# Reordering the last head pair of a fused cross-attention and gated LoRA kernel: units in one round, weights split earlier, residuals moved

## What was changed

It touches the last pair and what follows it.

- TensorE: the order `open, turn, open, pv, turn, open, pv, turn, open, pv, turn, last_out 0 and 1, pv` becomes, for each of the four units, `turn, open, pv`, and then the four `last_out`. The opens come in the order 0, 3, 1, 2.
- The last pair's output weights are loaded into `k_buf`, by a transfer that is issued between the sending and the fetching of the second exchange, and split before the softmax of the last pair. Before, they went through the shared slot of `w_raw` after the split of the previous pair's. The LoRA weights that follow in that slot are asked for earlier.
- GpSimd splits the slot `WV` in pair 1 and no longer behind pair 14.
- VectorE normalises unit 0 ahead of the splits of pair 14's units 0 and 1, and has a new order of copies, splits and residuals.
- The turns of the first four normalised rows use four banks and no longer two.

```diff
--- before.py
+++ after.py
@@ -207,8 +207,13 @@
 
         xn_ps = [score_ps[0], score_ps[1], turn_ps, pv_ps]
 
+        def xf_ps(i):
+
+            return xn_ps[i] if i < G else score_ps[i % 2]
+
         at_last = (ct_hi, ct_lo)
         wo_last = (ct_hi[:, HP, :], ct_lo[:, HP, :])
+        wo_last_raw = k_buf[:, 0:2, :].rearrange("p a n -> p (a n)")
         LAST = NPH - 1
 
         out_banks = [proj_ps[3], score_ps[0], score_ps[1], proj_ps[0], proj_ps[1], proj_ps[2], proj_ps[3], score_ps[0]]
@@ -292,6 +297,7 @@
         block_out, block_in = ([sem(f"block_{n}{t}") for t in range(2)] for n in ("out", "in"))
         pv_done, at_hi_done, at_split = sem("pv_done"), sem("at_hi_done"), sem("at_split")
         out_done, first_share = sem("out_done"), sem("first_share")
+        wo_last_in, wo_last_hi, wo_last_lo = sem("wo_last_in"), sem("wo_last_hi"), sem("wo_last_lo")
 
         resid_done, shift_done = sem("resid_done"), sem("shift_done")
         xf_done, xf_turned, xf_hi_done, xf_lo_done = sem("xf_done"), sem("xf_turned"), sem("xf_hi_done"), sem("xf_lo_done")
@@ -551,9 +557,12 @@
             sp.wait_ge(k_lo, LAST * PRODUCTS)
             load_w(WK, NPH)
             load_w(WQ, NPH)
-            for t in range(2):
-                exchange(LAST - 1, t)
-            refill(WO, LAST)
+            exchange(LAST - 1, 0)
+            send_blocks(LAST - 1, 1)
+            sp.wait_ge(k_sum, LAST)
+            sp.wait_ge(k_post, LAST * KPOSTS)
+            sp.dma_start(wo_last_raw, weights[LAST, WO]).then_inc(wo_last_in, 16)
+            fetch_blocks(LAST - 1, 1)
             for t in range(2):
                 sp.wait_ge(pv_done, (LAST - 1) * UNITS + 2 * t + 2)
                 load_v(LAST, t)
@@ -568,7 +577,8 @@
 
             for i in range(G):
                 load_x_again(i)
-            refill(WO, NPH)
+            sp.wait_ge(w_lo_done[WO], LAST)
+            load_w(WO, NPH)
             for i in range(G, 6):
                 load_x_again(i)
             sp.wait_ge(scores_done, UNITS * NPH)
@@ -781,6 +791,7 @@
             rest_ka(1, 6, 1, 0, 1)
             rest_ks(1, 7, 3)
             rest(WO, 0)
+            rest(WV, 1)
             with pool.Fori(1, LAST - 1) as a:
 
                 pool.wait_ge(probs_done, a * UNITS + UNITS)
@@ -792,14 +803,15 @@
             pool.wait_ge(probs_done, (LAST - 1) * UNITS + UNITS)
             add_mask(LAST)
             k_last_sum(LAST - 1)
-            for k in (WV, WK, WQ):
+            for k in (WK, WQ):
                 rest(k, 1)
+            pool.wait_ge(wo_last_hi, 1)
+            pool.tensor_tensor(wo_last[1], wo_last_raw, wo_last[0].bitcast(F32), ALU.subtract).then_inc(wo_last_lo, 1)
             rest(WO, LAST - 1)
-            rest(WO, LAST, *wo_last)
             for g in range(2):
                 inverse_root(3 + g, slice(g * G, (g + 1) * G), 1)
                 if g == 0:
-                    rest(WO, NPH)
+                    rest(WO, LAST)
 
         @block.scalar
         def _(act):
@@ -1133,6 +1145,8 @@
                 act.wait_ge(w_in[k], 16 * loads)
                 act.activation(w_hi[:, k, :], w_raw[:, k, :], ACT.Copy).then_inc(w_hi_done[k], 1)
 
+            act.wait_ge(wo_last_in, 16)
+            act.activation(wo_last[0], wo_last_raw, ACT.Copy).then_inc(wo_last_hi, 1)
             act.wait_ge(out_done, (LAST - 1) * B)
             lead(WO, LAST - 1)
             exps(LAST, 0)
@@ -1143,7 +1157,6 @@
             lead_at(LAST - 1, 2)
             lead_at(LAST - 1, 3)
             exps(LAST, 3)
-            lead(WO, LAST, wo_last[0])
             lead_at(LAST, 0, at_last[0])
             lead_at(LAST, 1, at_last[0])
             lead_at(LAST, 2, at_last[0])
@@ -1161,7 +1174,7 @@
 
             def lead_xf(i):
                 act.wait_ge(xf_turned, i + 1)
-                act.activation(xt_hi[:, :, i * P:(i + 1) * P], score_ps[i % 2][:, :].rearrange("p (c s) -> p c s", c=C),
+                act.activation(xt_hi[:, :, i * P:(i + 1) * P], xf_ps(i)[:, :].rearrange("p (c s) -> p c s", c=C),
                                ACT.Copy).then_inc(xf_hi_done, 1)
 
             def exp_gap(g):
@@ -1182,7 +1195,7 @@
                 lead_xf(i)
 
             act.wait_ge(first_share, B)
-            lead(WO, NPH)
+            lead(WO, LAST)
             norm_xf(G)
             exp_gap(0)
             for i in range(G + 1, B):
@@ -1581,14 +1594,10 @@
             add_bias(LAST, 0)
             add_bias(LAST, 1)
             add_bias(LAST, 2)
+            normalise(LAST, 0)
             rest_at(LAST - 1, 0)
             rest_at(LAST - 1, 1)
-            add_bias(LAST, 3)
-
-
-            dve.wait_ge(tanh_done, 1)
-
-            dve.wait_ge(acc_done, B * LAST)
+
 
             def residual(i):
 
@@ -1679,28 +1688,32 @@
                 return statistics(i)
 
             def rest_xf(i):
-                rest_xt(i, xf_hi_done, xf_lo_done, score_ps)
-
-            normalise(LAST, 0)
+                dve.wait_ge(xf_hi_done, i + 1)
+                dve.tensor_tensor(xt_lo[:, :, i * P:(i + 1) * P], xf_ps(i)[:, :].rearrange("p (c s) -> p c s", c=C),
+                                  xt_hi[:, :, i * P:(i + 1) * P].bitcast(F32), ALU.subtract).then_inc(xf_lo_done, 1)
+
+            dve.wait_ge(tanh_done, 1)
+            dve.wait_ge(acc_done, B * LAST)
+            copy_turned(LAST, 0)
+            normalise(LAST, 1)
+            add_bias(LAST, 3)
+            copy_turned(LAST, 1)
+            normalise(LAST, 2)
             rest_at(LAST - 1, 2)
+            copy_turned(LAST, 2)
             rest_at(LAST - 1, 3)
-            normalise(LAST, 1)
-            copy_turned(LAST, 0)
-            normalise(LAST, 2)
             normalise(LAST, 3)
-            copy_turned(LAST, 1)
+            copy_turned(LAST, 3)
+            last_rest(0)
+            last_rest(1)
             residual(0)
-            last_rest(0)
-            copy_turned(LAST, 2)
+            last_rest(2)
             residual(1)
-            last_rest(1)
-            residual(2)
-            copy_turned(LAST, 3)
-            last_rest(2)
-            residual(3)
             out_and_statistics(0)
             last_rest(3)
+            residual(2)
             out_and_statistics(1)
+            residual(3)
             out_and_statistics(2)
             ordered(out_and_statistics(3))
             variances(first).then_inc(var_done, 1)
@@ -2136,22 +2149,22 @@
             all_scores(LAST)
             values(LAST - 1)
             pe.wait_ge(w_lo_done[WO], LAST)
+            turn(LAST, 0)
             open_out(0)
-            turn(LAST, 0)
-            open_out(1)
             pv(LAST, 0)
             turn(LAST, 1)
-            open_out(2)
+            open_out(3)
             pv(LAST, 1)
             turn(LAST, 2)
-            open_out(3)
+            open_out(1)
             pv(LAST, 2)
             turn(LAST, 3)
-
-            pe.wait_ge(w_lo_done[WO], NPH)
+            open_out(2)
+            pv(LAST, 3)
+
+            pe.wait_ge(wo_last_lo, 1)
             last_out(0)
             last_out(1)
-            pv(LAST, 3)
             last_out(2)
             last_out(3)
             for b in range(BANKS, B):
@@ -2161,11 +2174,13 @@
             def turn_xf(i):
 
                 pe.wait_ge(xf_done, i + 1)
-                if i >= 2:
+                if i >= G:
 
                     pe.wait_ge(xf_lo_done, i - 1)
+                elif i >= 2:
+                    pe.wait_ge(at_split, NPH * UNITS)
                 for c in range(C):
-                    mm = pe.transpose(score_ps[i % 2][:, c * P:(c + 1) * P], xf[:, i % G, c * P:(c + 1) * P], ident[:, :])
+                    mm = pe.transpose(xf_ps(i)[:, c * P:(c + 1) * P], xf[:, i % G, c * P:(c + 1) * P], ident[:, :])
                 mm.then_inc(xf_turned, 1)
 
             def rows(i):
@@ -2179,7 +2194,7 @@
                     pe.wait_ge(hg_done, G)
                 else:
 
-                    pe.wait_ge(at_split, NPH * UNITS)
+                    pe.wait_ge(xf_lo_done, i // 2 + 3)
                 split_product(lg_ps(i), rows(i), lambda s, c: lg_w[s][:, c, :], C).then_inc(logits_done, 1)
 
             def base(i):
@@ -2259,7 +2274,7 @@
             for i in range(G, B):
                 logits(i)
 
-            pe.wait_ge(w_lo_done[WO], NPH + 1)
+            pe.wait_ge(w_lo_done[WO], NPH)
             lora(0)
             lora(1)
             turn_hg(1)
```

## The computation

```python
x = x + tanh(g_xattn) * xattn(layernorm(x), ctx, mask, bias, ...)
x = x + tanh(g_ffn) * ffn(layernorm(x), ...)

def xattn(hs, kv, mask, bias, ln_w, w_q, w_k, w_v, w_out):
    x = rmsnorm(hs, ln_w)
    h_q, h_k, h_v = (x @ w_q.T), (kv @ w_k.T), (kv @ w_v.T)      # 32 heads of 128
    score = where(mask, einsum('bqhd,bkhd->bhqk', h_q, h_k) + bias, -inf)
    attn = einsum('bhqk,bkhd->bqhd', where(mask, softmax(score), 0), h_v)
    return hs + attn.reshape(b, lq, 4096) @ w_out.T

def ffn(x, base_W, gate_W, lora_A, lora_B):                     # 28 experts, rank 8, top 2
    base, logits = x @ base_W.T, x @ gate_W.T
    gate = softmax over the top two logits, scattered to 28 experts
    h = einsum('nd,erd->ner', x, lora_A) * (gate * 2)[:, :, None]
    return base + einsum('ner,eor->no', h, lora_B)
```

## Baseline

| | |
|---|---|
| median of 3 runs | 828.31 us (827.61 to 829.34) |
| profiled execution | 828.25 us, span 826.5 us, granted clock 1.00 |
| TensorE busy over the span | 816.2 us (99%) |
| TensorE weight loads | 701.6 us (85%) |
| VectorE | 590.3 us (71%) |
| ScalarE | 380.5 us (46%) |
| GpSimd | 430.3 us (52%) |
| TensorE busy, 740 to 750 us | 7.89 of 10.00 us |
| VectorE busy, 740 to 750 us | 9.69 of 10.00 us |
| TensorE busy, 768 to 776 us | 7.10 of 8.00 us |
| chain that ended last | PE 90%, DVE 3%, issue 2%, ACT 1% |

### Profiler output for the unedited kernel

The page is one execution under the profiler, slowest core; times in us unless marked ns, Lnnn a source line. Parts: engine busy times, 40 slices in busy tenths (PEclk is TensorE's granted clock), DMA queues, the critical chain, the costliest instruction groups (busy, mean ns, idle before and its releaser), DMA issues.

```text
span 826.5 us, 14299 instructions
## 1 busy us (share of the span) xinstructions
PE 816.2 (99%) x4288; PEld 701.6 (85%) x4288; DVE 590.3 (71%) x1011; ACT 380.5 (46%) x1043; POOL 430.3 (52%) x402
## 2 busy tenths in 40 slices
PE   8999999999999999999999999999999999999998
PEld 7888888878888889888888888888888888887887
DVE  6985656767546254997778877887788778879852
ACT  5564444455251524556444644464446444651410
POOL 1366666680576273755774477447744774461200
PEclk9999999999999999999999999999999999999999
DMA  9347455543454545796556555655565556644002
GB/s 302 106 138 256 152 161 175 182 140 131 167 177 151 179 180 160 245 274 233 157 188 240 196 155 189 241 196 154 189 240 197 153 190 233 230 144 137 1 27 77
DMA packets 78991, 145.52 MB, mean 176 GB/s; under 512 B 7920, under 2 KB 45296, under 8 KB 77040
## 3 DMA queue, kind: packets, MB, share of 16 engines
q1 hardware_dynamic: 78960, 145.12, 52.8%
HBM read 94.77 MB, written 50.33 MB: 176 GB/s over the span
## 4 chain that ended last, share of the span: by engine, by line
PE 90%; DVE 3%; issue 2%; ACT 1%; DMA 1%; POOL 1%; SPq 1%; DVEq 0%; POOLq 0%
PE proj_ps L1945 17%; PE proj_ps L1751 14%; PE proj_ps L2001 12%; PE proj_ps L2020 8%; PE score_ps L1751 7%; PE score_ps L2020 5%; PE proj_ps L1819 4%; PE score_ps L1788 3%; PE pv_ps L2020 2%; PE turn_ps L2020 2%; PE proj_ps L2197 2%; PE pv_ps L2001 2%; PE turn_ps L2001 2%; PE score_ps L1819 2%; PE turn_ps L1788 2%
## 5 line engine op out<-in xcount | busy, mean ns | idle before, releaser
L607 POOL TENSOR_TENSOR comb<-mask_add,bias_sb 128x1024 f32<-128x1024 f32 x32 | 77.2, 2431 | 156.3 <-DVE attn L1480 156.3
L830 ACT ACTIVATE attn<-attn,neg_max 128x128 f32<-128x128 f32 x256 | 99.2, 390 | 35.8 <-DVE neg_max L1469 35.7
L1041 ACT ACTIVATE w_hi<-w_raw 128x256 fp32r<-128x256 f32 x105 | 39.9, 413 | 93.8 <-POOL w_raw L692 71.6
L1502 DVE TENSOR_TENSOR acc<-proj_ps,acc 128x512 f32<-128x512 f32 x70 | 48.2, 689 | 37.0 <-PE proj_ps L1751 37.0
L702 POOL TENSOR_TENSOR w_lo<-w_raw,w_hi 128x256 fp32r<-128x256 f32 x105 | 74.3, 747 | 0.0
L1751 PE MATMUL proj_ps<-w_hi,tf_hi 128*128 128x512 f32 x156 | 61.1, 391 | 0.4 <-DVE tf_lo L1498 0.4
L1751 PE MATMUL proj_ps<-w_lo,tf_hi 128*128 128x512 f32 x156 | 60.7, 389 | 0.0
L1751 PE MATMUL proj_ps<-w_hi,tf_lo 128*128 128x512 f32 x156 | 60.7, 389 | 0.0
L654 POOL TENSOR_TENSOR w_lo<-w_raw,w_hi 128x256 fp32r<-128x256 f32 x60 | 45.8, 769 | 23.0 <-ACT w_hi L904 22.8
L1349 DVE TENSOR_TENSOR w_lo<-w_raw,w_hi 128x1024 fp32r<-128x1024 f32 (+1 forms) x21 | 27.5, 1327 | 38.4 <-ACT w_hi L941 38.4
L1319 DVE TENSOR_TENSOR w_lo<-w_raw,w_hi 128x256 fp32r<-128x256 f32 x45 | 32.4, 723 | 27.5 <-ACT w_hi L899 27.1
(11 more groups left out here) (364 smaller groups left out, 2554.8 us busy)
## 6 DMA issues: line engine op xcount, KB each, us to landing
w_raw<-in_weights SPq DMA_DIRECT2D x51, 512.0 KB, 5.5
v_sb<-v_spill SPq DMA_DIRECT2D x32, 512.0 KB, 3.8
q_spill<-attn SPq DMA_DIRECT2D x60, 256.0 KB, 3.1
qt<-q_spill SPq DMA_DIRECT2D x15, 1024.0 KB, 4.8
block_spill<-block_sb SPq DMA_DIRECT2D x30, 512.0 KB, 3.5
attn<-block_spill SPq DMA_DIRECT2D x120, 128.0 KB, 3.0
w_raw<-in_v_weights SPq DMA_DIRECT2D x12, 512.0 KB, 4.3
v_spill<-v_sb SPq DMA_DIRECT2D x12, 512.0 KB, 4.7
```

What stands on the lines that cost most here:

```text
L607: pool.tensor_tensor(comb[:, j, :, :], mask_add[:, :, :], bias_sb[:, j:j + 1, :].to_broadcast([P, B, S]), ALU.add).then_inc(comb_done, 1)
L830: e = act.activation(probs[:, u, i, :], probs[:, u, i, :], ACT.Exp, bias=neg_max[:, u, i:i + 1], accum_out=row_sum[:, u, i:i + 1])
L1502: dve.tensor_tensor(acc[:, b, :], out_banks[b][:, :], acc[:, b, :], ALU.add).then_inc(acc_done, 1)
```

## Forecast, written ahead of the run

TensorE was taken to bound the kernel's end, busy almost throughout its last 105 us. Savings of 1.8 + 0.6 + 0.2 = 2.6 us gave 825.7 us, range 824.2 to 827.6; faster by over 0.2% 0.73.

## On the chip

The edit hardly moved the run time (-0.42%).

The changed kernel took 825.21 us (median of five runs, 824.43 to 825.76) against 828.80 us (827.61 to 829.34) beside it: ratio 0.9958, 95% interval 0.9944 to 0.9973, that is 3.6 us less, with 2.2 to 4.6 us inside the interval. The profiled execution has a span of 824.0 us, granted clock 1.00; TensorE is busy 815.4 us, VectorE 589.0 us.

The account below looks back on a forecast made before the run.

Parts of the forecast that it names:

- 2.52 us of idle time in the last pair: TensorE's idle time before the change ahead of the first output product, first turn and first two P.V; 0.5 to 0.9 us stays.
- the last pair gains about 1.8 us: Last pair: each unit's turn, output product and P.V hide VectorE's copies, and the 1.51 us multiply goes; about 1.8 us.
- the four waits: TensorE, last pair: 0.37, 0.61, 0.55 and 0.99 us ahead of first output product, first turn and first two P.V.
- the layer norm follows TensorE and doesn't eat the gain: Second layer norm: VectorE reaches the four first statistics about 2.3 us earlier, residuals behind the copies, so the gain stays.
- the wait ahead of the first normalised turn grows by a few tenths: TensorE ahead of the first turn of the normalised rows: the 0.23 us wait may grow by a few tenths.
- the 1.51 us multiply on [128 x 4]: VectorE beside GpSimd's split of the last output weights: the 1.51 us goes, as the split runs some ten us earlier.
- the four banks give 0.6 us: Turns of the normalised rows: with banks of their own, the 0.67 us wait for the banks' split goes; 0.6 us.
- a further 0.2 us: Last term of the sum 1.8 + 0.6 + 0.2 = 2.6 us, given without a place of its own.
- the way to a slower time: VectorE, without idle time from 739 to 762 us, falls behind, opening four waits of 1 us or more; slower 0.06.
- GpSimd's early split of the value slot: Pair 2: it pushes a mask addition by some 2 us, which has room.

## Afterwards

### Why the prediction was right, and where its terms were off

The main cause: the change takes away time in which TensorE stood still in the last pair and before the logits, and no wait of TensorE is listed from the logits to the end, so all of it arrives. The time from the previous pair's P.V to the logits fell from 38.13 to 34.97 us, 3.16 us less, and from there to the end both kernels take 51.08 us. Of this, 2.15 us lie ahead of the first normalised turn and 1.01 us behind it.

In the first part VectorE's chain decides. Its last long step before the root of the layer norm, the gathering of the statistics (BATCH_NORM_AGGREGATE), starts 26.63 us after the previous pair's P.V before the change and 24.49 us after it, 2.14 us earlier, and the first normalised turn follows it by 4.26 and 4.25 us; in each of the six other kernels measured it is 4.26 us. So VectorE set this turn in the kernel before too, and the waits taken from TensorE pay there as far as they let VectorE finish earlier.

```profile
763.92 0.83 DVE L1218 BATCH_NORM_AGGREGATE mean_var<-stats 128x2 f32<-128x6 f32 x4
```

Three parts of the change share the 3.16 us almost evenly. With the four banks alone the stretch is 1.05 us shorter (827.15 us against 828.32 us), with the early weights alone 1.28 us (827.78 against 828.32 us), with the new orders alone 1.11 us (827.09 against 828.74 us). These sum to 3.44 us, so 0.28 us is shared: on top of the orders the weights give 1.03 us with four banks and 1.13 us with two, and the banks give 1.02 us on top of the orders and 0.92 us on top of both. That the weights and the orders overlap because both shorten VectorE's work in the last pair is an argument, not a measurement; the weights and the banks without the orders were not tried.

Point by point:

- Forecast: the time falls, by 2.6 us, to 825.7 us. Measured: 825.21 us against 828.80 us, 3.6 us by the medians (2.2 to 4.6 us by the interval) and 3.16 us in the stretch that the change touches. Right in direction, and 0.6 us short in that stretch. The other 0.4 us of the medians' difference is inside the interval and isn't put down to a cause.
- Forecast: of 2.52 us of idle time in the last pair, 0.5 to 0.9 us is left, so the last pair gains about 1.8 us. This term was mis-sized. From the previous pair's P.V to the end of the last product ahead of the normalised turns (first turn less its wait), the kernel before took 30.66 us and the changed one 27.70 us: 2.96 us. What was left was sized about right: 0.24 us ahead of the fourth turn and 0.21 us ahead of the last P.V, from start to start, and next to nothing ahead of the third output product, though the idle time in brackets shows neither and TensorE is busy 10.00 of 10.00 us from 740 to 750 us. What was too small is the price of the four waits. A 512-column product has a row of 0.39 us, but the next one starts 0.23 us later, so the idle time in brackets understates a wait. Around the 0.99 us wait the products started at 749.02 and 750.41 us, 1.39 us apart, so it cost 1.16 us; the four waits cost 0.52, 0.78, 0.72 and 1.16 us, together 3.18 us and not 2.52 (the first is the 4.10 us from the start of the previous pair's P.V to the next instruction, 3.58 us in the changed kernel). The first instruction behind a wait is slow as well: 0.60 us from the waiting turn to the next product against 0.36 us, and 0.99 us against 0.89 us from each of the two P.V, 0.44 us more. That gives 3.18 + 0.44 - 0.45 = 3.17 us; the 0.2 us above the measured 2.96 us lies in steps that differ by under 0.1 us each. The Trainium skill ("TensorE: Matmul & The Clock Gate", "Step-by-step: what each phase is for") says that the drain of one matmul overlaps the fill of the next; the trace agrees, with rows of 0.39 us that start 0.23 us apart, though the profile measures only the starts of such rows and models their ends.

The last products ahead of the second, third and fourth wait in the kernel before, behind which TensorE's next instructions start at 743.63, 746.44 and 750.41 us:

```profile
742.62 0.40 PE L1751 MATMUL proj_ps<-w_lo,tf_hi 128*128 128x512 f32 x1
...
745.49 0.40 PE L1751 MATMUL proj_ps<-w_lo,tf_hi 128*128 128x512 f32 x1
...
749.02 0.40 PE L1751 MATMUL proj_ps<-w_lo,tf_hi 128*128 128x512 f32 x1
```

- Forecast: the layer norm follows TensorE and doesn't eat the gain; the wait ahead of the first normalised turn grows by a few tenths. This step failed: the wait grew from 0.23 to 1.04 us and gave back 0.81 of the 2.96 us, so that 2.15 us were left. VectorE, not TensorE, sets when the norm starts, in the kernel before as well. From 751 to 763 us it works through splits, residuals, output sums and statistics in a row, with one pause of 0.21 us. With two of the residuals worked out on one column of 512 the wait went and the stretch fell by a further 1.01 us. I had worked out when VectorE would be done (2.3 us earlier; it was 2.14 us earlier, counted from the previous pair's P.V), but had TensorE done too late to notice the difference. The two errors, 2.96 against 1.8 us and 0.81 against a few tenths, nearly cancel, and that the sum came out close is luck.
- Forecast: the 1.51 us multiply on [128 x 4] beside GpSimd's split becomes short and this helps. Right: 0.16 us. With the early weights alone, which bring this about, the stretch is 1.28 us shorter, close to the 1.35 us taken from the multiply. The multiply ends with GpSimd's split in both places in the last pair: at 748.01 and 747.99 us in the kernel before, at 749.75 and 749.74 us in the changed kernel with the weights split late.
- Forecast: the four banks give 0.6 us, and a further 0.2 us entered the sum with no row behind it. Measured with the banks alone: 1.05 us. The wait of 0.67 us is 0.84 us from start to start (770.53 and 771.60 us, less the 0.23 us step), and the third and fourth normalised turns, which took 0.98 us from 771.60 us to the next product, take 0.79 us (769.28 to 770.07 us) where they don't wait inside either.
- Forecast: VectorE falls behind at each unit and the time is 829.8 us (the way to a slower time). It didn't: the turns' copies each hide behind an output product, and the largest wait in the four units is the 0.24 us ahead of the fourth turn. Nor was VectorE without idle time: it paused for 0.35, 0.31, 0.75 and 0.21 us between 742 and 755 us.
- Forecast: GpSimd's early split of the value slot pushes a mask addition into room that it has. No wait of TensorE appears between 100 and 700 us that wasn't there before (0.6 and 0.3 us in both traces). It was not tried by itself.

The waits of TensorE from 700 us to the end in the changed kernel are one line, the last of the six of the kernel before (1.0, 0.7, 0.6, 0.5, 0.4 and 0.2 us), grown from 0.2 us:

```profile
PE score_ps L2183 <- ACT v_sb L1172: 1.0, 1, 1.0
```

ScalarE is named there, but it waited 11.8 us itself; behind it are VectorE's statistics and the root. This is the end of VectorE's row of work in the changed kernel, with no idle time ahead of it until the root comes back from GpSimd:

```profile
759.55 0.75 DVE L1612 SCALAR_TENSOR_TENSOR acc<-proj_ps,tanh_g,acc 128x512 f32<-128x512 f32 x1
760.33 0.69 DVE L1617 BATCH_NORM_STATS2 stats<-acc 128x6 f32<-128x512 f32 x1
760.94 0.73 DVE L1612 SCALAR_TENSOR_TENSOR acc<-proj_ps,tanh_g,acc 128x512 f32<-128x512 f32 x1
761.71 0.69 DVE L1617 BATCH_NORM_STATS2 stats<-acc 128x6 f32<-128x512 f32 x1
762.44 0.83 DVE L1231 BATCH_NORM_AGGREGATE mean_var<-stats 128x2 f32<-128x6 f32 x4
763.31 0.17 DVE L1232 TENSOR_SCALAR root_of<-mean_var 128x4 f32<-128x4 f32 x1
...
765.04 0.16 DVE L1224 TENSOR_TENSOR newton<-root 128x4 f32<-128x4 f32 x1 [0.91 <-POOL root L634]
```

### What to carry to other kernels

On an engine that is busy 99% of the time, list its few waits, count each from start to start (less the step of back-to-back instructions) and not by the idle time shown, and ask of each what releases it: here five of six waits went, by three edits worth 1.1 to 1.3 us each alone and 0.3 us less together than their sum. An idle time gone from the list is not a wait gone: 0.24 us was left where the engine looked busy throughout. When the bottleneck engine is sped up ahead of a join with a second engine, lay out both up to the join: the later of the two decides, and here 0.81 of 2.96 us were lost to it. A constant distance from one engine's last step to the other's next, here 4.25 to 4.26 us in eight kernels, shows which of the two decides. A few-element operation that takes many times its usual time (here 1.51 us for 0.16 us) is a sign of another engine; look at what runs beside it and ends with it.

### What the hardware showed that I had not expected

VectorE's multiply of two [128 x 4] tiles in SBUF, 0.16 us otherwise, took 1.51 us beside a 2.52 us split of GpSimd in the kernel before. In the changed kernel with the weights split late it took 1.01 us, and with two banks besides 0.77 us. It ended each time within 0.02 us of GpSimd's instruction. Under the same split of GpSimd (747.36 to 749.74 us in the changed kernel with the weights split late) a reciprocal with one input took its usual 0.17 us, and a subtraction of [128 x 512] with one input in PSUM its usual 0.68 us. So it is not all of VectorE that stands still: of two operations of the same size, the one with two inputs in SBUF was held and the one with one was not.

The last pair is not the only place. In the middle of the kernel before, the multiply of [128 x 512] that also reads two SBUF tiles, 0.69 us otherwise, took 1.19 us beside GpSimd, and a [128 x 4] one took 0.90 us and ended at 356.40 us, with GpSimd at 356.39 us:

```profile
341.70 1.19 DVE L1480 TENSOR_TENSOR attn<-attn,row_scale 128x512 f32<-128x512 f32 x1
...
355.50 0.90 DVE L1477 TENSOR_TENSOR row_scale<-row_scale,row_any 128x4 f32<-128x4 f32 x1
...
341.60 0.74 POOL L697 TENSOR_TENSOR w_raw<-w_raw 128x256 f32<-128x256 f32 x1
...
354.00 2.39 POOL L603 TENSOR_TENSOR w_lo<-w_raw,w_hi 128x1024 fp32r<-128x1024 f32 x1
```

This agrees with the Trainium skill ("SBUF — State Buffer", "Who interferes with whom"): "A DVE instruction with two SBUF inputs contends with a GpSimd instruction that reads SBUF". By these rows a large GpSimd operation is best put where VectorE works from PSUM.
